# Attention lead-in: another order for the second sequence's chain, three queues for the first transfers, lengths behind four exponentials

### What is the reference?

```python
def _L0_attn_b_ref(x, W1_q, W2_q, W1_k, W2_k, W_v, b_v, W_o, b_o):
    def exterior(p1, p2):
        parts = [p1[..., i] * p2[..., j] - p1[..., j] * p2[..., i] for i, j in _PAIRS]
        L = jnp.stack(parts, axis=-1)
        n = jnp.maximum(jnp.linalg.norm(L, axis=-1, keepdims=True), 1e-12)
        return L / n
    ...
    L_q = exterior(q1, q2)
    ...
    L_k = exterior(k1, k2)
    JL_k = L_k @ _J6.T
    attn = jnp.einsum('bqhc,bkhc->bhqk', L_q, JL_k) * scale
    attn = jnp.where(causal, attn, -jnp.inf)
    attn = jax.nn.softmax(attn, axis=-1)
    v = (x @ W_v + b_v).reshape(B, T, H, d_head)
    out = jnp.einsum('bhqk,bkhd->bqhd', attn, v).reshape(B, T, D)
    return out @ W_o + b_o

x = x + _L0_attn_a_ref(_layernorm(x, axis=-1), L0_attn_a_w_lin)
x = x + _L0_ffn_ref(_layernorm(x, axis=-1), L0_ffn_weight, L0_ffn_ln_gamma, L0_ffn_ln_beta)
x = x + _L0_attn_b_ref(_layernorm(x, axis=-1), L0_attn_b_W1_q, L0_attn_b_W2_q, L0_attn_b_W1_k, L0_attn_b_W2_k, L0_attn_b_W_v, L0_attn_b_b_v, L0_attn_b_W_o, L0_attn_b_b_o)
x = x + _L0_ffn_ref(_layernorm(x, axis=-1), L0_ffn_weight, L0_ffn_ln_gamma, L0_ffn_ln_beta)
...
```

### What was edited?

The transposes of sequence 1's rows move from behind units 0 and 1 of round 0 to behind units 7 and 8, and what follows in their chain moves with them; in round 1 the shift is three units, from round 2 on there is none. Sequence 0's transfers are shared by SyncE, ScalarE and GpSimd instead of SyncE and ScalarE, and the semaphores are renamed to suit. Sequence 1's length estimate goes behind the fourth exponential and sequence 2's normalization behind the fifth. Sequence 0's unit rows are made ahead of the layer before's last addition, its splits go ahead of the bias copy, and VectorE's copies of the value sums are reordered in rounds 0 and 1.

```diff
@@ -421,15 +421,11 @@
             if upd[stage] > 0:
                 e.wait_ge(s("x_updated"), B * upd[stage])
 
-        def q_loads(b):
-
-            return 16 * QK_LOADS // 2 * (b + 2)
-
-        def k_loads(b):
-
-            return 16 * QK_LOADS // 2 * b
-
-        def load_qk(e, b, side, halves=(0, 1)):
+        def loads(b):
+
+            return 16 * QK_LOADS // 2 * (b + 1)
+
+        def load_qk(e, b, side, signal, halves=(0, 1)):
 
             for x in range(3):
                 e.wait_ge(s("part_ready"), 6 * b + 3 * side + x + 1)
@@ -438,7 +434,7 @@
                         for half in halves:
                             first = ROWS_B * half + COMPS * slot
                             e.dma_start(qkT[b % 2][first:first + COMPS, :, T * side:T * side + T],
-                                        parts[HALF_ROWS * half:HALF_ROWS * (half + 1), side, x, :]).then_inc(s("k_loaded" if side == 1 and b > 0 else "q_loaded"), 16)
+                                        parts[HALF_ROWS * half:HALF_ROWS * (half + 1), side, x, :]).then_inc(s(signal), 16)
 
         @block.sync
         def _(e):
@@ -489,9 +485,7 @@
             for b in range(B):
                 if b >= 2:
                     e.wait_ge(s("scored"), UNITS * (b - 1))
-                load_qk(e, b, 0, (0, 1) if b > 0 else (0,))
-                if b == 0:
-                    load_qk(e, b, 1, (0,))
+                load_qk(e, b, 0, "loaded", (0, 1) if b > 0 else (0,))
             od = out.rearrange("(n p) c -> p n c", p=P)
             for b in range(B):
                 e.wait_ge(s("x_updated"), B * (len(ln_stages) - 1) + b + 1)
@@ -586,17 +580,19 @@
                         e.tensor_tensor(xv, xv, att_bias[:, :].unsqueeze(1).to_broadcast([P, NT, C]), ALU.add).then_inc(s("x_biased"), 1)
 
                     lengths(0, 0)
-                    ln_rstd(e, stage, 2, 0)
+                    load_qk(e, 0, 0, "loaded_by_pool", (1,))
+                    load_qk(e, 0, 1, "loaded_by_pool", (1,))
                     e.wait_ge(s("att_bias"), 1)
                     add_bias(0, 0)
                     add_bias(1, 1)
+                    ln_rstd(e, stage, 2, 0)
                     lengths(1, 1)
 
                     def body(b, q):
                         if inside(b + 1):
                             if b >= 1:
                                 e.wait_ge(s("scored"), UNITS * b)
-                            load_qk(e, b + 1, 1)
+                            load_qk(e, b + 1, 1, "loaded_by_pool")
                         if inside(b + 2):
                             add_bias(b + 2, q)
                         if inside(b + 3):
@@ -822,9 +818,8 @@
             def scores(b, q, u):
                 g, n = u // 9, u % 9
                 if u == 0:
-                    e.wait_ge(s("q_loaded"), q_loads(b))
-                    if b > 0:
-                        e.wait_ge(s("k_loaded"), k_loads(b))
+                    e.wait_ge(s("loaded"), loads(b))
+                    e.wait_ge(s("loaded_by_pool"), loads(b))
                 if not (isinstance(b, int) and b == 0 and u < 2):
                     e.wait_ge(s("p_ready"), UNITS * b + u - 1)
                 if n == 8:
@@ -935,14 +930,14 @@
                                 project(0, 0, 0, (0, 1))
                                 project(0, 0, 1, (2, 3))
                 elif stage == "attn":
-                    e.wait_ge(s("attn_init"), 1)
-                    e.wait_ge(s("b_v_wide"), 1)
-
-                    e.matmul(bank(4)[:, 0:C], b_v_wide[:, :], w_o[:, :], start=True, stop=False)
-                    e.matmul(bank(4)[:, 0:C], ones_row[:, :], b_o_row[:, :], start=False, stop=True).then_inc(s("bias_bank"), 1)
                     turn_side(0, 0)
                     turn_side(0, 1)
                     turn_z7(1, 1)
+                    e.wait_ge(s("attn_init"), 1)
+                    e.wait_ge(s("b_v_wide"), 1)
+
+                    e.matmul(bank(4)[:, 0:C], b_v_wide[:, :], w_o[:, :], start=True, stop=False)
+                    e.matmul(bank(4)[:, 0:C], ones_row[:, :], b_o_row[:, :], start=False, stop=True).then_inc(s("bias_bank"), 1)
                     project(1, 1, 0, (0, 1))
                     project(1, 1, 1, (2, 3))
                     value_rows(0, 0)
@@ -950,61 +945,57 @@
                     e.wait_ge(s("att_bias"), 1)
 
                     def body(b, q):
-                        first = b == 0
...
-                        scores(b, q, 17)
+
+                        later = (7, 3)[b] if b < 2 else 0
+                        for u in range(UNITS):
+                            scores(b, q, u)
+                            if inside(b + 1):
+                                if u == later:
+                                    turn_side(b + 1, 0)
+                                if u == later + 1:
+                                    turn_side(b + 1, 1)
+                            if b > 0:
+                                if u == 0:
+                                    weigh(b - 1, 1 - q, 4, 0)
+                                if u == 1:
+                                    weigh(b - 1, 1 - q, 4, 1)
+                                if u == 2:
+                                    weigh(b - 1, 1 - q, 5)
+                                if u == 4:
+                                    turn_pv(b - 1, 1)
+                            if inside(b + 2):
+                                if u == later + 3:
+                                    turn_z7(b + 2, q)
+                                if u == later + 4:
+                                    project(b + 2, q, 0, (0,))
+                                if u == later + (5 if later else 6):
+                                    project(b + 2, q, 0, (1,))
+                                if u == later + (6 if later else 7):
+                                    project(b + 2, q, 1, (2,))
+                                if u == later + (7 if later else 8):
+                                    project(b + 2, q, 1, (3,))
+                            if u == 5:
+                                weigh(b, q, 0, 0)
+                            if u == 6:
+                                weigh(b, q, 0, 1)
+                            if u == 8 and b > 0:
+                                turn_att(b - 1)
+                            if u == 9:
+                                weigh(b, q, 1, 0)
+                            if u == 10:
+                                weigh(b, q, 1, 1)
+                            if u == 11 and b > 0:
+                                out_rows(b - 1)
+                            if u == 12:
+                                weigh(b, q, 2)
+                            if u == (16 if b == 0 else 13) and inside(b + 1):
+                                value_rows(b + 1, 1 - q)
+                            if u == 14:
+                                weigh(b, q, 3, 0)
+                            if u == 15:
+                                weigh(b, q, 3, 1)
+                            if u == 16:
+                                turn_pv(b, 0)
                     pairs(e, body, fixed=True)
                     weigh(B - 1, 1, 4)
                     weigh(B - 1, 1, 5)
@@ -1273,24 +1264,26 @@
                     copy_z(0, 0)
                     ln_norm(e, stage, 1, 1)
                     guess_len(0, 0)
-                    load_qk(e, 0, 0, (1,))
                     copy_z(1, 1)
-                    load_qk(e, 0, 1, (1,))
-                    ln_norm(e, stage, 2, 0)
-                    guess_len(1, 1)
+                    load_qk(e, 0, 1, "loaded", (0,))
                     stage_gate(e, stage)
 
                     def body(b, q):
+                        later = (7, 3)[b] if b < 2 else 0
                         for u in range(UNITS):
                             expo_u(b, q, u)
-                            if u == 14 and inside(b + 2):
-                                guess_len(b + 2, q)
-                            if u == 3 and inside(b + 2):
+                            if b == 0 and u == 3:
+                                guess_len(1, 1)
+                            if b == 0 and u == 4:
+                                ln_norm(e, stage, 2, 0)
+                            if u == 3 + later and inside(b + 2):
                                 copy_z(b + 2, q)
                             if u == 9 and b > 0:
                                 copy_att(b - 1)
-                            if u == 12 and inside(b + 3):
+                            if u == (15 if b < 2 else 12) and inside(b + 3):
                                 ln_norm(e, stage, b + 3, 1 - q)
+                            if u == (17 if b < 2 else 14) and inside(b + 2):
+                                guess_len(b + 2, q)
                     pairs(e, body, fixed=True)
                     lead(e, stage, ln_norm)
                     copy_att(B - 1)
@@ -1592,10 +1585,9 @@
             def split(b, side):
 
                 e.wait_ge(s(("q_turned", "k_turned")[side]), b + 1)
```

(32 more changed lines are left out.)

### What did one profiled run look like?

How to read it: one execution, slowest core, us unless ns; L and a number is a source line. 1 busy time by engine, 2 the same in 40 slices (tenths; PEclk the granted TensorE clock), 3 DMA queues, 4 the chain that set the end, 5 groups by cost and what they waited for, 6 DMA issues and landing times.

```text
span 731.2 us, 16686 instructions
## 1 busy us (share of the span) xinstructions
PE 588.9 (81%) x6220; PEld 392.9 (54%) x6220; DVE 524.8 (72%) x1414; ACT 388.9 (53%) x691; POOL 275.9 (38%) x384
## 2 busy tenths in 40 slices
PE   1889974456589999999998567988777999999675
PEld 1677762454245455455444466877554555665454
DVE  7998858666657767766623768998898776676695
ACT  4598857321377877786787732221574222221474
POOL 7255565211335245244210322777445121111243
PEclk9999995565699999999999578999899999999999
DMA  8401123002113023113110000000000000000012
GB/s 324 98 2 32 32 89 116 0 1 65 34 35 67 27 42 67 32 37 67 34 35 2 1 1 0 1 0 0 2 0 1 0 1 0 1 0 1 1 43 73
DMA packets 35990, 24.98 MB, mean 34 GB/s; under 512 B 22298, under 2 KB 33116, under 8 KB 35532
## 3 DMA queue, kind: packets, MB, share of 16 engines
q1 hardware_dynamic: 31236, 19.24, 9.8%
q0 software_dynamic: 4032, 4.16, 2.9%
q10 hardware_dynamic: 648, 0.59, 0.3%
HBM read 10.32 MB, written 2.10 MB: 17 GB/s over the span
## 4 chain that ended last, share of the span: by engine, by line
PE 35%; issue 18%; DVE 17%; ACT 13%; POOL 7%; DVEq 5%; POOLq 4%; DMA 1%; ACTq 0%
ACT z L388 4%; PE ps L874 4%; POOL shared L440 4%; PE ps L1116 4%; PE ps L1111 3%; ACT shared L1182 3%; DVEq L351 2%; DVE shared L1796 2%; POOLq L372 2%; PE ps L1102 2%; PE ps L1103 2%; PE ps L853 2%; PE ps L924 2%; DVE st L350 2%; PE ps L687 2%
## 5 line engine op out<-in xcount | busy, mean ns | idle before, releaser
L1258 ACT ACTIVATE shared<-ps 128x1024 f32<-128x1024 f32 x144 | 144.6, 1024 | 50.7 <-PE ps L853 49.9
L369 POOL TENSOR_TENSOR rstd<-arg,minus_half 128x4 f32<-128x4 f32 (+1 forms) x56 | 64.0, 1143 | 229.9 <-DVE arg L357 149.3
L388 ACT ACTIVATE z<-x_tile,shift,rstd 128x128 f32<-128x128 f32 (+1 forms) x192 | 78.4, 483 | 47.8 <-POOL shift L373 43.4
L874 PE MATMUL ps<-shared 128*32 128x512 f32 (+7 forms) x1024 | 79.2, 417 | 6.8 <-DVE shared L1614 6.6
L440 POOL DMA_DIRECT2D shared<-shared x84 | 48.5, 585 | 52.8 <-PE ps L853 46.8
L853 PE MATMUL ps<-shared 36*64 36x448 bf16 (+7 forms) x1024 | 57.4, 289 | 0.0
L526 POOL TENSOR_TENSOR shared<-shared 128x512 f32<-128x512 f32 x32 | 35.5, 1109 | 42.4 <-ACT shared L1173 42.3
L407 PE MATMUL ps<-ident,z 128*128 128x128 f32 x128 | 27.6, 355 | 26.5 <-ACT z L388 25.3
L350 DVE BATCH_NORM_STATS2 st<-x_tile 128x6 f32<-128x128 f32 (+1 forms) x224 | 48.3, 277 | 0.0
L874 PEld LDWEIGHTS ps<-shared 128*32 128x32 f32 x1024 | 25.5, 109 | 41.7 <-issue 32.2
L1182 ACT ACTIVATE shared<-shared 128x128 f32<-128x128 f32 x128 | 44.3, 495 | 0.0
(11 more groups left out here) (194 smaller groups left out, 1405.6 us busy)
## 6 DMA issues: line engine op xcount, KB each, us to landing
shared<-shared SPq DMA_DIRECT2D x96, 48.0 KB
shared<-shared POOLq DMA_DIRECT2D x84, 48.0 KB, 3.4
shared<-in_x_blocks SPq DMA_DIRECT2D x4, 512.0 KB, 6.7
x_tile<-in_x SPq DMA_DIRECT2D x1, 2048.0 KB, 11.1
shared<-shared SPq DMA_DIRECT2D x16, 128.0 KB, 2.6
shared<-in_zeros SPq DMA_DIRECT2D x2, 1024.0 KB, 6.2
out_x<-x_tile SPq DMA_DIRECT2D x8, 256.0 KB, 2.3
late<-in_dft_f SPq DMA_DIRECT2D x1, 768.0 KB, 4.2
```

The lines of the kernel that those rows point to most:

```text
L369: ins = e.tensor_tensor(rstd[q][:, 0:k, :], arg[q][:, 0:k, :], minus_half[:, 0:k * NT].rearrange("p (k i) -> p k i", k=k), ALU.pow)
L388: ins = e.activation(z[q][:, i, :], x_tile[:, tile(seq(stage, b), i)], ACT.Identity, bias=shift[q][:, i:i + 1], scale=rstd[q][:, 0, i:i + 1])
L874: ins = e.matmul(bank(4)[32 * i:32 * i + 32, KB * j:T], v_pair[q][:, j, 4 * g + i, :], pr_, start=(j == 0), stop=(j == 4))
L1258: e.activation(dst, src, ACT.Exp, scale=SCALE).then_inc(s("p_ready"), 1)
```

### How fast was the old version?

| | before |
|---|---|
| median of three runs | 729.62 us |
| the profiled execution, its time | 733.06 us |
| its span | 731.2 us |
| TensorE matmul busy | 588.9 us (81%) |
| VectorE busy | 524.8 us (72%) |
| ScalarE busy | 388.9 us (53%) |
| GpSimd busy | 275.9 us (38%) |

### Did it help?

The edit cost 0.59% of the run time.

The changed kernel takes 732.29 us (median of 20 runs, 728.83 to 737.0), the kernel before 727.41 us (median of 20, 724.75 to 732.41). The ratio is 1.0059, with a 95% interval of 1.0042 to 1.0076: it is slower by 3 to 5.5 us, where 7 us faster was forecast.

A forecast was written before the change was run, and what follows sets the result against it. The prediction took the kernel, where the change acts, as bound by a chain of waits, not an engine. 729.6 - 11 (first round's end) + 4 (rounds 1 and 2) = 722.6 us; predicted 722.5, range 715 to 729.

The forecast's parts named there:

- First step: Round 0 of the attention: its end, near 220 us before, was put 11 us earlier, counted as time saved.
- 9.21 us stop: TensorE after the first scores at 181.87 us: it stands for the second sequence's late rows; the change removes this.
- Second step: Rounds 1 and 2: third sequence's split delays the value-sum copy, estimate behind unit 17 delays fourth sequence's transpose; 4 us charged.
- The low clock: TensorE in round 0: granted clock 0.50 from 190 to 200 us, expected still to cover much of the round.
- The forecast's own way to no gain: Rounds 1 to 3: delayed chains stall TensorE 4 us each, the 11 us are given back, about 731 us.
- Third step: Start of round 0: transfers issued from three queues and earlier splits bring first scores near 178 us, from 191.49.
- The value copy: VectorE, round 0: copy behind the lengths ends near 186 us, 188.8 before, so weighing waits 2 to 3 us.
- The normalization behind the fifth exponential: ScalarE, round 0: the normalization moved there adds a wait, no size given.

### Why was the prediction wrong: it counted the lead of the scores as time saved?

**The main cause.** The attention is paced by the loop from one sequence's unit rows to the next one's, and the change stretched two passes of that loop while a lead of the exponentials did not shorten it. In the steady rounds, from sequence 4's unit rows on, a pass takes 27.1 to 27.2 us in all six traces, and the kernels end in the order in which sequence 3's unit rows come. Most of a pass is TensorE's own work: in the kernel before it was busy for 47.4 of the 50 us from 220 to 270 us. In round 1 the change placed TensorE's transposes and projections three units later, the length estimate for sequence 3 behind the last exponential of the round, and ScalarE's normalization of sequence 4 behind unit 15 instead of 12. The interval from sequence 2's unit rows to sequence 3's became 32.0 us (247.79 minus 215.80) instead of 27.1 (245.87 minus 218.76). The next interval was 29.1 us, with TensorE standing 4.20 us and its granted clock at 0.82 and 0.84 in the stretches 240 to 250 and 250 to 260 us, both at 1.00 before. With round 1 alone put back on its old schedule, the kernel took 726.91 us against 727.48 for the kernel before and 732.29 for the changed one (ratios to the kernel before 0.9989 and 1.0059). With ScalarE's two places in round 1 alone put back, it took 729.02 us, and the two intervals were 30.1 and 27.1 us: these two places carry most of the loss. What TensorE's and VectorE's order in round 1 adds shows in the traces alone (sequence 3's unit rows 1.3 us later than with all of round 1 put back); the times of the two kernels overlap in their intervals.

**First step that failed: the first round's end comes 11 us sooner, and that is gain.** TensorE did lose its 9.21 us stop, and the exponentials did run 11.4 us ahead at unit 15 of round 0, counted from a row ahead of the change (VectorE's last row of sequence 0's squared lengths, the common row below). But ScalarE then stood 4.89 us for sequence 3's normalization, a wait that the forecast didn't see, and the lead at the start of round 1 was 4.9 us. More important, the lead of the exponentials was no gain in itself. With that normalization moved behind unit 17, unit 16's exponential came 5.9 us sooner and the kernel took 731.19 us, as slow as the changed one (interval of the ratio 1.0016 to 1.0066). With rounds 0 and 1 on the old schedule, the stop was there again, 8.04 us long, and the kernel took 725.97 us, faster than before (interval 0.9943 to 0.9992). Removing that wait and putting round 1 back were not tried together, so what the lead would be worth then stays open. The unit rows of sequence 1 came only 0.5 us sooner in the changed kernel and those of sequence 2 only 1.0 us. Those were the numbers to forecast.

Why so little of the earlier start reached sequence 1's unit rows, GpSimd's timeline after shows:

```profile
183.30 1.03 POOL L369 TENSOR_TENSOR rstd<-arg,minus_half 128x4 f32<-128x4 f32 x1 [7.76 <-DVE arg L357]
185.49 0.20 POOL L373 TENSOR_TENSOR shift<-minus_mean,rstd 128x4 f32<-128x4 f32 x1 [1.15 <-issue]
185.80 0.40 POOL L567 TENSOR_TENSOR shared<-shared 128x128 f32<-128x128 f32 x1
```

Sequence 1's squared lengths were ready 3.9 us sooner (22.3 us from the common row against 26.2), but GpSimd has sequence 2's normalization (L369, L373) ahead of their refinement (L567), and the change put the statistics for it behind sequence 1's lines on VectorE. With rounds 0 and 1 on the old schedule the estimate ran at 181.19, ahead of the exponentials, and the refinement still began only at 185.18. No run puts that order back.

**Second step: rounds 1 and 2 pay 4 us.** The mechanisms were those that the forecast named: sequence 2's split held up the copy of the value sums, so that TensorE stood 2.48 us in round 1, and with the estimate behind unit 17, at 244.94, TensorE stood 4.20 us for sequence 3's transpose. From TensorE's timeline after (L1606 is the copy of the value sums):

```profile
221.89 0.66 PE L877 MATMUL ps<-ident,shared 128*128 128x128 f32 x4 [2.48 <-DVE shared L1606]
```

The size was off: from 4.9 us ahead at the start of round 1 to 5.8 us behind at the last exponential is 10.7 us, not 4. The low clock, which the forecast saw in round 0 only, came back with each of the long stops: 0.71 from 210 to 220 us behind a stop of 5.20 us that ScalarE's wait caused, 0.83 from 220 to 230 behind the 2.48 us, and 0.82 and 0.84 in the two stretches from 240 to 260 behind the 4.20 us, all at 1.00 before. The Trainium skill's page "TensorE: Matmul & The Clock Gate", in its Part 1 on the clock gate, says that "the default state is throttled, and activity releases the throttle"; the trace agrees, with a granted clock of 0.50 in a stretch in which TensorE was busy for 4.31 of 10 us, between 1.00 in the stretch before and 0.98 in the one behind, in the kernel with round 1 on the old schedule. The forecast's own way to no gain, delayed chains that give everything back, named the right kind of mechanism, but that its 731 us is near the 732.29 measured is luck: it had TensorE standing 4 us in each of three rounds and meant a loss of 1.4 us from 729.6, the median of three runs, where the loss was 4.9 us from 727.41, the median of twenty.

**Third step: the first scores near 178 us.** They came at 180.46, and counted from the common row that is 21.4 us against 20.8 before: no sooner at all. The splits began sooner, as forecast, and GpSimd and ScalarE had issued theirs by 173.42. But the data came late, and last on queue q10, which is ScalarE's: it has 648 packets before, for twelve transfers, and 324 after, for six. From the view of DMA queues of the changed kernel, for 178 to 179 and for 179 to 180 us (packets, MB, share of 16 engines):

```profile
q10 hardware_dynamic: 57, 0.05, 22.9%
...
q10 hardware_dynamic: 16, 0.01, 8.2%
```

Forecasting by the time of issue left out the time of the data: sharing the issues between three queues did not bring the last packet in sooner (near 179.5 us, 20.4 from the common row, against near 181.1 and 20.1 before). No run parted the queues, so what slowed q10 stays open.

**What held, and charges that fell away.** The stop of 9.21 us went away, and the four exponentials ran ahead of the length estimate. The value copy was off the path: it ended at 184.47, and weighing began at 185.87 without the 2 to 3 us of waiting that the forecast charged. The normalization behind the fifth exponential, also charged with a wait, followed it at 186.53 without one. The low clock, expected to cover much of round 0, was over sooner: 0.50 from 180 to 190 us, but 0.91 and 0.94 in the next two stretches of 10 us.

### What carries over to other kernels?

Before pricing the removal of a stop, find the loop that repeats from round to round and ask how much sooner its next pass can start; a lead that does not reach that loop is slack, however large: here a lead of 11.4 us of the exponentials came with 1.0 us at sequence 2's unit rows. When a lead-in is shifted and then led back to the steady order in a few rounds, price the rounds in which it is led back: here the chain was longer there than in the steady rounds, and what it lost once stayed lost. Compare traces from a common point ahead of the change, since two executions can reach it 2 us apart.

### What did the hardware show beyond that?

In the changed kernel VectorE's negation of the means (L356), 0.17 us in other rounds, took 1.76 us, while GpSimd's addition of the bias (L580) ran. From the timelines of VectorE and GpSimd (L436 is the issue of transfers):

```profile
202.08 1.76 DVE L356 TENSOR_SCALAR minus_mean<-mv 128x4 f32<-128x4 f32 x1
...
195.69 6.81 POOL L436 DMA_DIRECT2D shared<-shared  x12 [7.83 <-DVE shared L1594]
202.52 1.29 POOL L580 TENSOR_TENSOR x_tile<-x_tile,att_bias 128x512 f32<-128x512 f32 x1
204.06 1.04 POOL L369 TENSOR_TENSOR rstd<-arg,minus_half 128x4 f32<-128x4 f32 x1 [0.26 <-DVE arg L357]
208.27 0.93 POOL L373 TENSOR_TENSOR shift<-minus_mean,rstd 128x4 f32<-128x4 f32 x1 [3.16 <-issue]
```

It ends at 203.84, 0.03 us behind GpSimd's row. It is 1.75 to 1.77 us in the three other kernels that keep round 0's changed order of VectorE and GpSimd, and 0.17 us with rounds 0 and 1 on the old schedule, where GpSimd's row is over when it starts. The Trainium skill's page "SBUF — State Buffer", in its section "Who interferes with whom", says that VectorE, in operations such as this one, and GpSimd can want the same pair of SBUF ports, which is an exclusive lock: whoever issues first holds it for the whole instruction, and the other stands still. The trace agrees in the common end. By that rule VectorE, whose row starts 0.44 us ahead of GpSimd's, would have kept the pair had it been free. VectorE was the one that waited; GpSimd was still issuing transfers until 202.50, and no run shows which of its two rows VectorE waited for.

The last two lines show a second thing: between the end of GpSimd's rstd and the shift that follows it lie 3.16 us; rstd had begun 1.6 us after GpSimd had issued twelve transfers. Without transfers the same gap is 0.15 us at 409 us of this trace, but 1.15 us at 404, and in the kernel before it was 0.14 us at 176 us, while transfers of SyncE and ScalarE were under way. It was there before the change too (2.27 us behind GpSimd's own transfers), but ScalarE then came to the normalization at 212.54, after the shift; in the changed kernel it came sooner and had to wait. No run here parts GpSimd's transfers from other causes.
